# Two-layer recurrent block on eight cores: output tiles of layer 0 spread over the recurrence, residual adds on DVE, first expert's weights loaded early

## The edit

The second half's products go to `yhx` and to parts of g0 that are already transposed, so the first half's tiles no longer have to be done before them. They are issued one per 4 groups (groups 35, 39, ... 63), each with its sums, moments and normalization in the groups after. The second half's tiles use three pairs of buffers (one new, two of the recurrence's) and four PSUM slots, with residual loads issued three tiles ahead. The residual add and the normalization move to DVE. Router weights and the first expert's weights load in group 40, into space that is kept through both layers; the ring of projection weights shrinks from 4 to 3 buffers. Bias casts of layer 1 come behind the choice of expert, and layer 1's final residual adds are done by DVE in halves.

```diff
-    return kb.dma("gpsimd", f"s_wz{n % 4}", lambda e: e.dma_start(
-        out=kb.sb[f"wz{n % 4}"][:], in_=kb.H["l0_wz"][fc]))
+    return kb.dma("gpsimd", f"s_wz{n % 3}", lambda e: e.dma_start(
+        out=kb.sb[f"wz{n % 3}"][:], in_=kb.H["l0_wz"][fc]))
...
-            t_wz[n + 3] = emit_wz_load(kb, n + 3, t_conv.get(n - 1))
+            t_wz[n + 3] = emit_wz_load(kb, n + 3, t)
...
-        if h == 1 and c == 0:
-            need("vector", t_out[7])
+        if h == 1 and c > 1:
+            need("vector", t_tp[c - 2])
         t_y[it] = do("vector", lambda e: e.tensor_tensor(
-            yh[:, c * W:(c + 1) * W], PY, gr[:], ALU.mult))
+            y_of(h, c), PY, gr[:], ALU.mult))
...
+    def bufs(i):
+        k = max(i - 7, 0) % 3
+        return (*sums_x[k], k, i - 1 if i <= 7 else i - 3 if k == 0 or i > 9 else None)
+    def load_x(i):
...
+        need("sync", t_add.get(last))
+        t_x[i] = dma("sync", f"s_xr{k}", lambda e: e.dma_start(out=x[:], in_=xr[i]))
...
-        t_add[i] = do("gpsimd", lambda e: e.tensor_tensor(
-            sgt[b][:], sgt[b][:], xres[b][:], ALU.add))
+        t_add[i] = do("vector", lambda e: e.tensor_tensor(g[:], g[:], x[:], ALU.add))
...
+    def normalize(i):
...
+        t = t_tp1[i] = do("vector", lambda e: e.tensor_scalar(
+            out=g0[:, i * D:(i + 1) * D], in0=g[:], scalar1=L[:, 2:3],
+            scalar2=L[:, 5:6], op0=ALU.add, op1=ALU.mult))
...
-        for i in tiles.get(s, ()):
-            project_out(i)
-            if i > 0:
-                norm_1(i - 1)
-                norm_2(i - 1)
...
+        if s == 40:
+            kb.t_gw = dma("gpsimd", "s_gw", lambda e: e.dma_start(
+                out=sb["gw"][:], in_=H["l1_gw"][:, :]))
+            kb.t_wgu0 = dma("gpsimd", "s_wgu0", lambda e: e.dma_start(
+                out=sb["wgu0"][:], in_=H["l1_wgu"][0]))
+        if q == 0 and 0 <= j < 8:
+            k, P = pair()
+            ring["free"][k] = project_out(j, P, ())
+        if q == 1 and 0 <= j < 8:
+            sums(j)
+            moments(j)
+        if q == 2 and 0 <= j < 8:
+            normalize(j)
+            if j < 7:
+                load_x(j + 1)
...
-    project_out(8)
-    for i in range(8, 16):
-        if i < 15:
-            project_out(i + 1)
-        norm_1(i)
-        norm_2(i)
+    for i in range(8, 18):
+        if i < 16:
+            P, free = slots[i % 4]
+            slots[i % 4] = (P, [project_out(i, P, free)])
+            sums(i)
+            if i + 3 < 16:
+                load_x(i + 3)
+        if i < 17:
+            moments(i - 1)
+            inv_std(i - 1)
+        if i > 8:
+            normalize(i - 2)
...
-    t_wgu = {e_: load_wgu(e_, None) for e_ in two}
+    t_wgu = {0: kb.t_wgu0, 1: load_wgu(1, None)}
...
-            need("gpsimd", t_x[k][0], t_x1[i])
-            t_y[i] = do("gpsimd", lambda e: e.tensor_tensor(y, y, x, ALU.add))
+        need("vector", v, t_x1[i])
+        t_y[i] = do("vector", lambda e: e.tensor_tensor(
+            y[:, s * 512:(s + 1) * 512], y[:, s * 512:(s + 1) * 512],
+            x[:, s * 512:(s + 1) * 512], ALU.add))
...
```

More of the change, by code:

```diff
@@ L263, in build @@
     kb.S("epst", (128, 1), F32)
+    kb.S("wgu0", (128, 4096), BF16)
+    kb.S("gw", (128, 64), BF16)
     kb.PSALL = kb.PSUM("PS", (128, 4096))
@@ L278, in emit_l0 @@
                           ("wz0", (128, 1536), BF16), ("wz1", (128, 1536), BF16),
-                          ("wz2", (128, 1536), BF16), ("wz3", (128, 1536), BF16),
+                          ("wz2", (128, 1536), BF16),
                           ("dv128", (128, 4), F32), ("thd", (128, 32), F32),
@@ L334, in emit_l0_ffn @@
     pwq = kb.S("pwq", (128, 64), BF16)
-    fb = kb.S("fb", (64, D), F32)
+    fb = sb["wgu0"][0:64, 2048:4096].bitcast(F32)
     fbh = kb.S("fbh", (64, D), BF16)
@@ L342, in emit_l0_ffn @@
     ones1 = kb.S("ones1", (1, 128), F32)
-    wy_f = kb.S("wy_f", (128, D), F32)
+    wy_f = sb["wgu0"][:, 0:2048].bitcast(F32)
     nsr = kb.S("nsr", (128, 8), F32)
@@ L362, in emit_l0_ffn @@
                      ("c_bones", sb["bones"][:]), ("l0_theta_r", sb["thd"][:]),
-                     ("l0_bconv_r", sb["bconv"][:]), ("l0_wy", wy_f[:]),
+                     ("l0_bconv_r", sb["bconv"][:]), ("l0_wy", wy_f),
                      ("l0_ns", nsr[:]), ("l0_wconv_sr", svec[:, 0:4]),
@@ L761, in emit_l0_attn @@
     wout = kb.S("wout", (128, 8 * D), BF16)
-    sgt = [kb.S(f"sgt{i}", (128, D), F32) for i in two]
-    xres = [kb.S(f"xres{i}", (128, D), F32) for i in two]
+    yhx = kb.S("yhx", (128, 2 * W), BF16)
+    sums_x = [(kb.S("sgt", (128, D), F32), kb.S("xres", (128, D), F32)),
+              (xv[0], xv[1]), (frac[0], frac[1])]
     PY, PM = PS[:, 2048:3072], PS[:, 3072:4096]
@@ L784, in project_z @@
         fc = c + 8 * kind
-        wz = sb[f"wz{n % 4}"]
+        wz = sb[f"wz{n % 3}"]
         k, P = pair()
@@ L815, in project_conv @@
         c, n = it % 8, 2 * it + kind
-        fc, wz, z = c + 8 * kind, sb[f"wz{n % 4}"], zr[kind]
+        fc, wz, z = c + 8 * kind, sb[f"wz{n % 3}"], zr[kind]
         k, P2 = pair()
@@ L1003, in emit_l0_attn, with y_of, project_out @@
     x1v = H["x1"].rearrange("(n p) d -> n p d", p=128)
[L1004 to L1013, removed]
+    t_x, t_mul1, t_add, t_store, t_sum, t_rs, t_tp = {}, {}, {}, {}, {}, {}, {}
+    def y_of(h, c):
+        if h == 0:
+            return yh[:, c * W:(c + 1) * W]
+        if c < 2:
+            return yhx[:, c * W:(c + 1) * W]
+        return g0[:, (c - 2) * D:(c - 1) * D]
+    def bufs(i):
+        k = max(i - 7, 0) % 3
+        return (*sums_x[k], k, i - 1 if i <= 7 else i - 3 if k == 0 or i > 9 else None)
+    def load_x(i):
+        _, x, k, last = bufs(i)
+        if k:
+            need("sync", t_frac[63], t_u[63], t_abs[63])
+        need("sync", t_add.get(last))
+        t_x[i] = dma("sync", f"s_xr{k}", lambda e: e.dma_start(out=x[:], in_=xr[i]))
+    def project_out(i, P, free):
+        il = i % 8
+        g, x, k, last = bufs(i)
+        need("tensor", t_y[8 * (i // 8) + 7], t_wout, *free)
         for s in two:
@@ L1017, in project_out @@
                     P[:, _s * 512:(_s + 1) * 512],
-                    yh[:, _c * W + il * 128:_c * W + (il + 1) * 128],
+                    y_of(i // 8, _c)[:, il * 128:(il + 1) * 128],
                     wout[:, _c * D + _s * 512:_c * D + _s * 512 + 512],
@@ L1021, in project_out, with sums, moments @@
                 t = do("tensor", f) if (s, c) == (1, 7) else kb.op("tensor", f)
[L1022 to L1027, removed]
-        t_add[i] = do("gpsimd", lambda e: e.tensor_tensor(
-            sgt[b][:], sgt[b][:], xres[b][:], ALU.add))
-        need("sync", t_add[i])
[L1031 to L1036, removed]
+        if k:
+            need("vector", t_frac[63], t_u[63], t_abs[63])
+        if last is not None and last in t_store:
+            need("vector", t_store[last], t_sum[last], t_tp1[last])
+        need("vector", t)
+        v = t_mul1[i] = do("vector", lambda e: e.tensor_tensor(
+            g[:], P, g0[:, i * D:(i + 1) * D], ALU.mult))
+        need("vector", v, t_x[i])
+        t_add[i] = do("vector", lambda e: e.tensor_tensor(g[:], g[:], x[:], ALU.add))
+        need("sync", t_add[i])
+        t_store[i] = dma("sync", f"s_x1{k}", lambda e: e.dma_start(
+            out=x1v[i], in_=g[:]))
+        return v
+    t_tp1 = {}
+    def sums(i):
+        g, L = bufs(i)[0], lst1[:, i * 8:(i + 1) * 8]
+        need("scalar", t_add[i], t_afrfree[0])
         t = do("scalar", lambda e: e.activation(
-            xres[b][:], sgt[b][:], AF.Identity, bias=0.0, scale=1.0,
-            accum_out=L[:, 0:1]))
+            afr[:], g[:], AF.Identity, bias=0.0, scale=1.0, accum_out=L[:, 0:1]))
         need("scalar", t)
[L1041 to L1044, removed]
+        t_afrfree[0] = t_sum[i] = do("scalar", lambda e: e.activation(
+            afr[:], g[:], AF.Square, bias=0.0, scale=1.0, accum_out=L[:, 1:2]))
+    def moments(i):
+        L = lst1[:, i * 8:(i + 1) * 8]
+        need("vector", t_sum[i])
         v = do("vector", lambda e: e.tensor_scalar(
@@ L1051, in norm_1, with inv_std @@
         need("vector", v)
-        v = do("vector", lambda e: e.scalar_tensor_tensor(
+        t_rs[i] = do("vector", lambda e: e.scalar_tensor_tensor(
             out=L[:, 3:4], in0=L[:, 1:2], scalar=1.0 / D, in1=L[:, 3:4],
             op0=ALU.mult, op1=ALU.subtract))
-        need("scalar", v)
+    def inv_std(i):
+        L = lst1[:, i * 8:(i + 1) * 8]
+        need("scalar", t_rs[i])
         t = do("scalar", lambda e: e.activation(
@@ L1058, in norm_1 @@
         need("scalar", t)
-        t = do("scalar", lambda e: e.activation(
+        t_rs[i] = do("scalar", lambda e: e.activation(
             L[:, 5:6], L[:, 4:5], AF.Exp, bias=0.0, scale=-0.5))
[L1061 to L1072, removed]
+    def normalize(i):
+        g, L = bufs(i)[0], lst1[:, i * 8:(i + 1) * 8]
+        need("vector", t_rs[i], t_mul1[i], t_add[i])
```

(77 more changed lines are left out.)

## The computation

```python
# layer 0, per core: x is (2048, 1024)
z = conv4(x @ W_in) + b_conv                  # causal, depthwise, on layernorm(x)
x_val, gate = z[:D], silu(z[D:2*D])
cs = cumsum([p_w*poly*cos(phi), p_w*poly*sin(phi), p_w])   # along the sequence
y = (re_n @ W_re + im_n @ W_im)               # normalized running averages
attn = y * gate @ W_out                       # the output tiles
x1 = x + attn * ffn(...)                      # ffn: quantized linear, kept as g0
# layer 1, on xn = layernorm(x1)
logits = xn @ gate_w.T                        # 8 experts, one-hot choice
moe = down(per expert gate/up projection, masked)
out = x1 + attn1(xn) * silu(moe)
```

## Baseline

| what | value |
|---|---|
| time, median of 3 runs | 2421.64 us (2417.73 to 2427.65) |
| the profiled execution's own time | 2435.23 us |
| its span, slowest core | 2433.7 us (cores 2410.6 to 2433.7) |
| mean granted clock, dies 0 and 1 | 0.814, 0.838 |
| PE busy | 1702.1 us (70%) |
| DVE busy | 1344.4 us (55%) |
| ACT busy | 1278.5 us (53%) |
| GpSimd busy | 253.1 us (10%) |
| chain that ended last | PE 40%, DVE 21%, ACT 18%, issue 13%, DMA 4% |

### Its profile

The page is one execution under the profiler, slowest core; times in us unless marked ns, Lnnn a source line. Parts: engine busy times, 40 slices in busy tenths (PEclk is TensorE's granted clock), DMA queues, the critical chain, the costliest instruction groups (busy, mean ns, idle before and its releaser), DMA issues.

```text
span 2433.7 us, 23368 instructions; the slowest of 8 cores (2410.6 to 2433.7 us)
## 1 busy us (share of the span) xinstructions
PE 1702.1 (70%) x7314; PEld 663.0 (27%) x7445; DVE 1344.4 (55%) x1747; ACT 1278.5 (53%) x1463; POOL 253.1 (10%) x276
## 2 busy tenths in 40 slices
PE   0157366666555664529999986985678998777875
PEld 0012122222222221214444432332553333111221
DVE  8787599999569997214332036145754443233442
ACT  1583388888678897411111123133436666877651
POOL 1000033323120000200000000000110000000111
PEclk9988777776777776759999999998569887767776
DMA  6442311111241100472220021011121101010122
GB/s 163 113 99 44 56 27 19 20 26 20 82 111 20 26 1 1 136 142 62 52 52 26 1 48 22 1 18 21 30 46 18 18 14 35 18 35 18 52 70 95
DMA packets 103697, 113.24 MB, mean 47 GB/s; under 512 B 80148, under 2 KB 80564, under 8 KB 101496
## 3 DMA queue, kind: packets, MB, share of 16 engines
q1 hardware_dynamic: 91192, 71.05, 10.8%
q0 software_dynamic: 12384, 40.69, 10.2%
HBM read 115.96 MB, written 16.81 MB: 55 GB/s over the span
## 4 chain that ended last, share of the span: by engine, by line
PE 40%; DVE 21%; ACT 18%; issue 13%; DMA 4%; POOL 1%; SPq 1%; DVEq 0%; ACTq 0%; POOLq 0%
PE PS L1338 9%; PE PS L1379 5%; PE PS L1747 4%; DVE cs L926 4%; PE PS L1879 4%; ACT pt L1854 3%; PE PS L1841 3%; PE PS L1556 2%; PE PS L1933 2%; DVE rt L1472 2%; PE PS L790 2%; DMA xres<-x 2%; PE PS L821 2%; ACT frac L878 1%; ACT sqr L1483 1%
## 5 line engine op out<-in xcount | busy, mean ns | idle before, releaser
L1854 ACT ACTIVATE pt<-PS,negb 128x1024 bf16<-128x1024 f32 (+2 forms) x256 | 240.0, 984 | 125.6 <-PE PS L1841 123.9
L1338 PE MATMUL PS<-xn_fm,wgu 128*128 128x512 bf16 x1003 | 222.4, 382 | 1.3 <-issue 0.2
L956 PE MATMUL PS<-sq,bones 128*128 128x512 bf16 x252 | 97.8, 529 | 175.5 <-ACT sq L939 175.2
L926 DVE TENSOR_TENSOR_SCAN cs<-vr,carr 128x1024 bf16<-128x1024 bf16 x64 | 151.8, 2403 | 0.0
L1348 ACT ACTIVATE rl<-PS 128x1024 bf16<-128x1024 f32 x32 | 32.7, 1023 | 224.6 <-PE PS L1338 224.6
L790 PE MATMUL PS<-xn_fm,wz 128*128 128x512 bf16 x501 | 127.3, 407 | 31.4 <-SPq L111 26.3
L1747 PE MATMUL PS<-RQ,wp 128*128 128x512 bf16 x507 | 139.2, 424 | 11.5 <-DVE RV L1722 8.5
L926 DVE TENSOR_TENSOR_SCAN cs<-vr 128x1024 bf16<-128x1024 bf16 x64 | 143.7, 2277 | 0.0
L1338 PEld LDWEIGHTS PS<-xn_fm,wgu 128*128 128x128 bf16 x1024 | 100.7, 98 | 122.7 <-issue 3.6
L939 ACT ACTIVATE sq<-cs 128x1024 bf16<-128x1024 bf16 x128 | 127.8, 1046 | 6.7 <-DVE cs L926 4.9
L1841 PE MATMUL PS<-RK,RV 64*128 64x512 bf16 (+3 forms) x640 | 104.6, 410 | 26.4 <-ACT pt L1854 19.3
(11 more groups left out here) (278 smaller groups left out, 3331.6 us busy)
## 6 DMA issues: line engine op xcount, KB each, us to landing
wz<-l_wz POOLq DMA_DIRECT2D x32, 384.0 KB, 4.6
xt<-x SPq DMA_DIRECT2D x8, 1024.0 KB, 6.2
xres<-x SPq DMA_DIRECT2D x16, 512.0 KB, 4.2
x<-sgt SPq DMA_DIRECT2D x16, 512.0 KB, 2.9
wgu<-l_wgu POOLq DMA_DIRECT2D x8, 1024.0 KB, 10.4
wp<-l_wproj POOLq DMA_DIRECT2D x32, 256.0 KB, 3.5
RQ<-x SPq DMA_DIRECT2D x16, 512.0 KB, 4.1
out<-RQ SPq DMA_DIRECT2D x16, 512.0 KB, 2.9
```

The lines of the kernel that those rows point to most:

```text
L926: t_vrfree[r] = t_scan[s] = do("vector", lambda e: e.tensor_tensor_scan(cs[r][k][:], vr[r][:], vr[r][:], init, ALU.add, ALU.bypass))
L956: t = do("tensor", lambda e, _s=s2, _r=r: e.matmul(PM[:, _s * 512:(_s + 1) * 512], bones[:], sq[_r][k][:, _s * 512:(_s + 1) * 512], start= ...
L1338: g = (lambda e, _w=w, _f=f, _d=dc, _b=bb, _t=tt: e.matmul(PS[:, _b + _f * 512:_b + (_f + 1) * 512], _w[:, _d * 512 + _f * 128:_d * 512 + ...
L1854: e.activation(pt[_g][:, 0:_o], PS[:, _b:_b + _o], AF.Exp, bias=sb["negb2"][:, _h:_h + 1], scale=0.125))
```

## Expected

The prediction took three stretches to be bound by order, not by an engine's work. Savings of 28 + 21 + 9 = 58 us from 2421.6, with 4 allowed for lower clock and busier DVE, gave 2368 us, range 2346 to 2394.

## On the chip

The kernel now needs 3.0% less time.

The changed kernel took 2354.84 us in the median (2344.3 to 2462.38, 4 runs) beside 2424.64 us for the kernel before; the ratio is 0.9701, 95% interval 0.9638 to 0.9764, about 70 us less.

A forecast was written before the change was run, and what follows sets the result against it.

The forecast's parts named there:

- Second-half tiles: Layer 0's output tiles from 969 to 1049 us: loads running ahead open the load-and-add ring, 52 us, saving 28.
- The estimate of 4.6 us a tile on DVE: Layer 0's second half: product, add, normalization and three small operations take DVE about 4.6 us per tile with gaps.
- Recurrence: Stretch with bunched first-half tiles, 610 to 720 us: spreading them over the groups saves 9 us.
- a sum that is off in both its terms: Bunched tiles cost 61 us (46 idle, 15 work); eight spread tiles cost 32 of DVE work plus 20 of in-order waits.
- The condition given for a slower kernel: In-order waits over 14 us per spread tile lose 55 and eat both other savings: about 2430 us; chance slower 0.03.
- Start of layer 1: Layer boundary: resident router weights and later casts start expert matmuls about 10 us after 1049 instead of 33, saving 21.
- Final adds on DVE: Residual adds moved to DVE at the kernel's end: worth about nothing, since loads stay serial there.
- Lower clock, 4 us allowed: Whole kernel: 4 us allowed for a lower granted clock and busier DVE later, together.
- the 4 allowed for later losses: The single allowance of 4 us, for a lower granted clock and for DVE being busier later.

The follow-up runs named there:

- run 19: Not a label, 19 is microseconds: the changed kernel with down-projection weights issued after the first two masks, profiled at 2325.33 us beside 2344.3.

## Looking back

### Why the prediction was right, and where it was not

**What made the kernel faster.** Mainly layer 0's second-half output tiles, which now run with their residual loads ahead: on cores 4 to 7 the kernel's span fell by 79 us, and 33 of them went in this tail, which took 46 us instead of 79. Another 17 went in the recurrence, 21 by the earlier start of the experts, of which 13 were given back, and 21 in layer 1's attention and end, by its final adds. In the tail the reason is order. Before, each second-half tile was a ring of a residual load of some 4.3 us, a 2.35 us GpSimd add, a store's and a transpose's issue, 8.7 us a tile; now three loads run ahead and a tile is 4.15 us of DVE work. With the loads put back to one tile ahead alone, the tail took 15 us more and the ring stood in the chain of waits again at 6.2 us a tile; with only layer 0's adds put back on GpSimd, it took 8 us more. The other 10 were not separated. Moving the adds to DVE helps only with the loads ahead: in the kernel before, the adds moved alone changed nothing (1.0013, 0.999 to 1.0037), since DVE then waited in order for each load and layer 0 lost 17 us while layer 1 gained 18. In the recurrence, spreading the first half's tiles over the groups gave about 10 of the 17 us: with layer 0's adds left on GpSimd the changed kernel's last product came at 955.9 us, beside 966.0 before and 949.0 with the adds on DVE. The earlier start of the experts was not undone alone; the trace shows it.

**Second-half tiles, forecast 52 us, saving 28.** Right in mechanism, the gain a little small: 46 us, saving 33. The estimate of 4.6 us a tile on DVE was 4.15.

**Recurrence, forecast saving 9.** Right in direction, measured 17, but by a sum that is off in both its terms. It set 61 us for the bunched tiles (46 of idle DVE, 15 of work) against 52 for the spread ones (32 of work, 20 of in-order waits). From 290 us to the recurrence's last product, DVE's idle time on cores 4 to 7 fell by 21 us (97.0 to 75.8) where the sum has 26, and its busy time rose by 4 (579.1 to 583.2) where the sum has 17. So the waits were sized too small: DVE stood idle 15.9 us ahead of the spread tiles' products, for the projection on PE, and 16.8 ahead of their moments, for ACT's sums, some 33 in all (core 4, 608 to 947 us):

```profile
L1047 DVE TENSOR_TENSOR sgt<-PS,g 128x1024 f32<-128x1024 f32 x8 | 9.8, 1225 | 15.9 <-PE PS L1036 15.9
...
L1070 DVE TENSOR_SCALAR lst<-lst 128x1 f32<-128x1 f32 x7 | 1.1, 154 | 16.8 <-ACT sqd L1064 16.8
```

And the added work was sized too large: the sum charged the adds to DVE as 10 us more, but on GpSimd they had cost DVE as much by holding up its instructions. With the adds alone moved, in the kernel before, DVE's busy time stayed at 578.8 us, and its scans went from 2405 to 2337 ns in the mean. Before:

```profile
L926 DVE TENSOR_TENSOR_SCAN cs<-vr,carr 128x1024 bf16<-128x1024 bf16 x60 | 142.4, 2405 | 0.0
```

The condition given for a slower kernel does not add up either: waits of over 14 us a tile were to lose 55 us in the recurrence, but with 32 us of work against 61 a loss of 55 needs 10.5 a tile. Measured were 4.

**Start of layer 1, forecast saving 21.** This is the step that failed: "The mask still has to arrive, but two PSUM halves let PE run on". The first expert's matmuls did start as early as forecast (9 us after the barrier instead of 31), and the mask cost PE at most 1.4 us. But PE did not run on, because of a load that the sentence leaves out: after the first 32 matmuls PE stood idle for the bias casts, 14.5 us on the slowest core and 10.7 to 14.1 on cores 4 to 7. The change had moved these casts behind the choice of expert, and the expert's second 32 matmuls wait for them. The first masked product came 28.9 us after the first matmul instead of 16.0, so 13 of the 21 us were given back. The cause was traffic: on the slowest core the chain waited 23.50 us for the bias load, and the mask's store took 24.1 us to land, 10.1 before. With the 4 MB of down-projection weights issued only after the masks, DVE waited at most 2.0 us for the bias load, the store landed in 2.3 us and the kernel took 2326.31 us, with the profiled run 19 less than the changed kernel's (15 on cores 4 to 7).

**Final adds on DVE, forecast "worth about nothing".** Wrong, and in the other direction than the start of layer 1: the attention stretch got 14 us shorter and the end 7. The forecast counted only the serial loads at the end. It missed that a GpSimd add of 2.36 us holds up DVE: the longest mask product took 2348 ns with the adds on GpSimd and 226 ns without, while the median stayed at about 220. With those adds back on GpSimd alone, attention took 12.4 us more and the end 6.6. The page of before carried the hint, a mean of 306 ns for a 128 x 128 product. The Trainium skill, in "SBUF — State Buffer", section "Who interferes with whom", says that a DVE instruction with two SBUF inputs, or in a two-port mode, and a GpSimd instruction that reads SBUF exclude each other for a whole instruction. The traces here agree: a product of 0.22 us stretched to 2.37.

**Lower clock, 4 us allowed.** Not seen: on cores 4 to 7 the mean granted clock was 0.838 before and 0.847 after, and the 714 us between the first masked product and the attention stretch did not change.

The nearness of 2368 us to 2354.84 is in part luck. The forecast was 54 us less, and on cores 4 to 7 the kernel got 79 shorter: 13 too much at the start of layer 1 stood against 21 too little in layer 1's adds, 8 in the recurrence, 5 in the tail and the 4 allowed for later losses. The shortest execution, 2344.3 us, lies just below the range of 2346 to 2394.

### What to carry to other kernels

When an operation moves to an in-order engine, ask what it waits for there and what stands behind it: layer 0's adds on DVE were worth 15 us of layer 0 with loads running ahead, and in the kernel without them layer 0 lost 17. An early start is only a gain up to the next thing that must arrive, so list everything that the next instructions wait for (here the mask and the biases), and look at what large transfers, not yet needed, are in flight. An operation on an engine off the critical path can still be paid for by its neighbour; compare the longest with the median duration of a short instruction.

### What the runs showed of the hardware

A GpSimd add of 2.35 us stretched DVE instructions of very different kinds: a 128 x 1 product from 0.17 to 2.24 us, a 128 x 128 bfloat16 product from 0.22 to 2.37, and in the mean a one-input float32 subtraction of a constant from 689 to 1133 ns and a scan from 2337 to 2405. Eight adds of 1.23 us moved from GpSimd to DVE left DVE's busy time in the recurrence where it was, 578.8 us beside 579.1.

A small store issued by SyncE took 2.3 us to land with 1 MB of weights issued since the barrier and 24.1 with 5 MB (1.5 to 3.0 and 20.7 to 23.7 on cores 4 to 7), although the weights were issued from another queue. The Trainium skill, in "DMA: Bandwidth & Descriptors", section "Queues, rings and completion order", says that each DMA engine takes turns between queues by whole packets; how long a packet here keeps the others waiting, no run shows.
